# Second layer norm moved from ScalarE to VectorE, bias added by two one-row matmuls, and feed-forward weights loaded at the start of the projection stage

### Which function is being tuned?

```python
x = x + elu(attention(layernorm(x), adj) @ W_out + b_out)   # "hidden @ W_out + b_out", then elu
h = layernorm(x)                                            # (x - mean) / sqrt(var + 1e-5)
shared = relu(h @ up_w.T) ** 2 @ down_w.T                   # SHARED = 2048
routed = top-2 of 8 experts on h @ fc1_w.T, then @ fc2_w.T
x = x + routed + shared
```

### Which lines change?

The normalisation into `xn2` leaves ScalarE (scale and bias from two extra GpSimd products) and becomes one VectorE instruction that subtracts the mean and multiplies by 1/std; GpSimd keeps only the root. The bias, so far one matmul over 128 rows of which two hold its high and low part, becomes two matmuls over one row each. The five loads of `up_sb` and the first half of `down_sb`, so far issued by ScalarE between tiles 2 and 10, are issued as two at the start of the stage, ahead of its other work.

```diff
--- before.py
+++ after.py
@@ -594,9 +594,7 @@
         hn = place("hn", 28928, [2, D])
         hT = place("hT", 24832, [2, 2, KD, P], f32r)
         wo_parts = place("wo_parts", 20736, [2, KD, D], f32r)
-        bout_parts = place("bout_parts", 29952, [D], f32r)
-        bout_high = place("bout_high", 30464, [D], f32r)
-        BROWS, BLOW = 64, 32
+        bout_parts = place("bout_parts", 29952, [2, D], f32r)
         pos = place("pos", 30976, [2, D])
         neg = place("neg", 32000, [2, D])
 
@@ -607,8 +605,7 @@
         stat62 = place("stat62", 52864, [2, 6])
         mv2 = place("mv2", 52880, [T, 2])
         std2, rstd2 = place("std2", 52912, [T]), place("rstd2", 52928, [T])
-        halves = place("halves", 52944, [2])
-        minus_half, minus_one = halves[:, 0:1], halves[:, 1:2]
+        minus_half = place("minus_half", 52944, [1])
         zeros = place("zeros", 52952, [LAT])
         tri = place("tri", 52952, [P])
         corr_sb = place("corr_sb", 53080, [E])
@@ -664,7 +661,8 @@
             if t >= 2:
                 pe.wait_ge(pos_ready, t - 1)
 
-            nc.tensor.matmul(bank[2 + t % 2][:, :], ones_r, bout_parts, start=True, stop=False)
+            for a in range(2):
+                nc.tensor.matmul(bank[2 + t % 2][:, :], ones_r[0:1, :], bout_parts[0:1, a, :], start=(a == 0), stop=False)
             terms = [(k, a, b) for k in range(KD) for a, b in ((0, 0), (0, 1), (1, 0))]
             for n, (k, a, b) in enumerate(terms):
                 last = nc.tensor.matmul(bank[2 + t % 2][:, :], hT[:, t % 2, a, k, :], wo_parts[:, b, k, :],
@@ -708,7 +706,7 @@
                 sp.wait_ge(unit_in_psum, UNITS - 3)
                 sp.dma_start(wo_sb, w_out.rearrange("(k p) n -> p k n", p=P)).then_inc(wo_loaded, 16)
                 sp.dma_start(ident2, ident_in[:, :]).then_inc(c2_loaded, 16)
-                sp.dma_start(bout_sb[0:BROWS, :], b_out[None, :].to_broadcast([BROWS, D])).then_inc(c2_loaded, 16)
+                sp.dma_start(bout_sb[0:1, :], b_out[None, :]).then_inc(c2_loaded, 16)
                 sp.dma_start(gate_sb, gateT.rearrange("(k p) e -> p k e", p=P)).then_inc(c2_loaded, 16)
                 for t in range(2):
                     sp.dma_start(xr[:, t, :], x[t * P:(t + 1) * P, :]).then_inc(xr_loaded[t], 16)
@@ -781,7 +779,7 @@
                 act.wait_ge(lo_ready, H)
                 act.wait_ge(unit_in_psum, UNITS - 2)
                 nc.scalar.copy(wo_parts[:, 0, :, :], wo_sb)
-                nc.scalar.copy(bout_high[0:BROWS, :], bout_sb[0:BROWS, :]).then_inc(wo_high, 1)
+                nc.scalar.copy(bout_parts[0:1, 0, :], bout_sb[0:1, :]).then_inc(wo_high, 1)
                 act.wait_ge(wo_low, 1)
                 copy_h(act, 0)
                 copy_h(act, 1)
@@ -828,13 +826,9 @@
 
                     dve.wait_ge(wo_high, 1)
                     nc.vector.tensor_tensor(wo_parts[:, 1, :, :], wo_sb, wo_parts[:, 0, :, :].bitcast(f32), ALU.subtract)
-                    steps[0] += 1
-                    nc.vector.memset(bout_parts.bitcast(f32), 0.0).then_inc(dve_step, 1)
-                    dve.wait_ge(dve_step, steps[0])
-                    nc.vector.tensor_copy(bout_parts[0:1, :], bout_high[0:1, :].bitcast(f32))
-                    nc.vector.tensor_tensor(bout_parts[BLOW:BLOW + 1, :], bout_sb[BLOW:BLOW + 1, :],
-                                            bout_high[BLOW:BLOW + 1, :].bitcast(f32), ALU.subtract)
-                    nc.vector.tensor_scalar(ones_r, ident2, 0.0, 1.0, ALU.mult, ALU.add).then_inc(wo_low, 1)
+                    nc.vector.tensor_tensor(bout_parts[0:1, 1, :], bout_sb[0:1, :], bout_parts[0:1, 0, :].bitcast(f32),
+                                            ALU.subtract)
+                    nc.vector.tensor_scalar(ones_r[0:1, :], ident2[0:1, :], 0.0, 1.0, ALU.mult, ALU.add).then_inc(wo_low, 1)
 
                 def body(p, last=False, first=False):
                     for k in range(4):
@@ -999,7 +993,9 @@
             sp.wait_ge(x1_stored_late, 16 * (T - EARLY))
 
         def project_act(act):
+            act.dma_start(up_sb, upT.rearrange("(k p) f -> p k f", p=P)).then_inc(up_loaded, 16)
             half = FS // 2
+            act.dma_start(down_sb[:, 0:half, :], downT[0:half * P, :].rearrange("(f p) n -> p f n", p=P)).then_inc(down_loaded[0], 16)
 
             def elu_parts(t):
 
@@ -1011,13 +1007,6 @@
                 act.wait_ge(neg_step, t + 1)
                 nc.scalar.activation(neg[:, t % 2, :], neg[:, t % 2, :], ACT.Exp, scale=-1.0).then_inc(e_ready, 1)
 
-            def norm(t):
-                act.wait_ge(std2_ready, 3 * t + 3)
-                if t >= 2:
-                    act.wait_ge(xt2_in_psum, t - 1)
-                nc.scalar.activation(xn2[:, t % 2, :], x1[:, t, :], ACT.Identity, bias=std2[:, t:t + 1],
-                                     scale=rstd2[:, t:t + 1]).then_inc(xn2_ready, 1)
-
             def high_of_xt(t):
                 act.wait_ge(xt2_in_psum, t + 1)
                 nc.scalar.copy(xt[t // TT][:, 0, :, (t % TT) * P:(t % TT + 1) * P],
@@ -1027,27 +1016,17 @@
                 if 2 <= t + 1 < T:
                     copy_h(act, t + 1)
                 if t == T - 1:
-                    act.wait_ge(up_loaded, 16 * KD)
+                    act.wait_ge(up_loaded, 16)
                     act.wait_ge(x1_stored, 16 * EARLY)
                     act.wait_ge(xn2_ready, EARLY)
                     high_a(act, 0)
                     high_a(act, 1)
                 elu_parts(t)
-                if t in (2, 4, 6, 8):
-                    k = t // 2 - 1
-                    act.dma_start(up_sb[:, k, :], upT[k * P:(k + 1) * P, :]).then_inc(up_loaded, 16)
-                if t == 10:
-                    act.dma_start(down_sb[:, 0:half, :], downT[0:half * P, :].rearrange("(f p) n -> p f n", p=P)
-                                  ).then_inc(down_loaded[0], 16)
                 if t >= LAGX:
                     high_of_xt(t - LAGX)
-                if t >= 2:
-                    norm(t - 2)
             act.dma_start(down_sb[:, half:, :], downT[half * P:, :].rearrange("(f p) n -> p f n", p=P)).then_inc(down_loaded[1], 16)
-            norm(T - 2)
             relu(act, 0)
             high_of_xt(T - 3)
-            norm(T - 1)
             high_a(act, 2)
             high_b(act, 0)
             relu(act, 1)
@@ -1067,7 +1046,6 @@
             high_b(act, 2)
 
         def project_pool(pool):
-            nc.gpsimd.memset(minus_one, -1.0)
             nc.gpsimd.memset(minus_half, -0.5).then_inc(ones_ready, 1)
             pool.wait_ge(ones_ready, 2)
 
@@ -1075,10 +1053,6 @@
 
                 pool.wait_ge(var2_ready, t + 1)
                 nc.gpsimd.tensor_tensor(rstd2[:, t:t + 1], std2[:, t:t + 1], minus_half, ALU.pow).then_inc(std2_ready, 1)
-                pool.wait_ge(std2_ready, 3 * t + 1)
-                nc.gpsimd.tensor_tensor(std2[:, t:t + 1], mv2[:, t, 0:1], rstd2[:, t:t + 1], ALU.mult).then_inc(std2_ready, 1)
-                pool.wait_ge(std2_ready, 3 * t + 2)
-                nc.gpsimd.tensor_tensor(std2[:, t:t + 1], std2[:, t:t + 1], minus_one, ALU.mult).then_inc(std2_ready, 1)
 
             for t in range(T + 3):
                 if 3 <= t < T:
@@ -1103,6 +1077,13 @@
                 step(nc.vector.bn_aggr(mv2[:, t, :], stat62[:, t % 2, :]))
                 nc.vector.tensor_scalar(std2[:, t:t + 1], mv2[:, t, 1:2], EPS, None, ALU.add).then_inc(var2_ready, 1)
 
+            def norm(t):
+                dve.wait_ge(std2_ready, t + 1)
+                if t >= 2:
+                    dve.wait_ge(xt2_in_psum, t - 1)
+                nc.vector.tensor_scalar(xn2[:, t % 2, :], x1[:, t, :], mv2[:, t, 0:1], rstd2[:, t:t + 1],
+                                        ALU.subtract, ALU.mult).then_inc(xn2_ready, 1)
+
             def low_of_xt(t):
                 dve.wait_ge(xth_copied, t + 1)
                 cols = slice((t % TT) * P, (t % TT + 1) * P)
@@ -1117,11 +1098,15 @@
                     low_a(dve, 1)
                 if t >= 1:
                     residual(t - 1)
+                if t >= 2:
+                    norm(t - 2)
                 if t >= LAGX + 1:
                     low_of_xt(t - LAGX - 1)
+            norm(T - 2)
             residual(T - 1)
             low_of_xt(T - 4)
             low_a(dve, 2)
+            norm(T - 1)
             square(dve, 0)
             low_of_xt(T - 3)
             low_b(dve, 0)
```

### What does the profiler show before the change?

The page is one execution under the profiler, slowest core; times in us unless marked ns, Lnnn a source line. Parts: engine busy times, 40 slices in busy tenths (PEclk is TensorE's granted clock), DMA queues, the critical chain, the costliest instruction groups (busy, mean ns, idle before and its releaser), DMA issues.

```text
span 1055.0 us, 27201 instructions
## 1 busy us (share of the span) xinstructions
PE 996.6 (94%) x11240; PEld 886.6 (84%) x11240; DVE 800.4 (76%) x1183; ACT 677.6 (64%) x1006; POOL 257.7 (24%) x304
## 2 busy tenths in 40 slices
PE   5995889999999999999888999999999999999998
PEld 4874889999999999998667888888888878778887
DVE  6775899999999999994888333448775669875554
ACT  2658999999999898942776333344454546655441
POOL 1103014433433344353541000000065000006500
PEclk9997989999999999999999999999999999999999
DMA  8791111111111111530766000020063124453342
GB/s 302 253 299 51 42 62 44 43 42 63 42 43 59 46 42 43 197 110 19 239 229 199 1 1 1 1 80 1 26 209 115 50 80 132 125 172 103 90 131 99
DMA packets 53904, 102.58 MB, mean 97 GB/s; under 512 B 6224, under 2 KB 26320, under 8 KB 53264
## 3 DMA queue, kind: packets, MB, share of 16 engines
q1 hardware_dynamic: 47744, 82.96, 23.8%
q10 hardware_dynamic: 2976, 9.57, 2.8%
q0 software_dynamic: 3072, 8.39, 2.5%
HBM read 74.82 MB, written 26.08 MB: 96 GB/s over the span
## 4 chain that ended last, share of the span: by engine, by line
PE 44%; DVE 4%; DMA 2%; ACT 2%; issue 1%; POOL 1%; SPq 0%; DVEq 0%; ACTq 0%; POOLq 0%
PE bank L1306 16%; PE bank L1773 16%; PE bank L1850 2%; PE bank L1801 1%; PE bank L1802 1%; PE bank L1804 1%; PE bank L670 1%; DMA xs<-sorted_latent_rows 1%; DMA xr<-in_x 1%; PE bank L1758 1%; PE bank L1820 1%; PE bank L1756 1%; PE bank L1794 1%; DVE hid L1097 1%; DVE hid L1100 1%
## 5 line engine op out<-in xcount | busy, mean ns | idle before, releaser
L732 ACT ACTIVATE arena<-arena 128x1024 fp8e4<-128x1024 f32 x320 | 336.5, 1135 | 2.4 <-ACT arena L724 1.4
L962 PE MATMUL bank<-arena 128*128 128x132 f16 x4096 | 285.7, 222 | 19.0 <-DVE arena L818 7.8
L962 PEld LDWEIGHTS bank<-arena 128*128 128x128 fp8e4 x4096 | 246.6, 98 | 21.0 <-issue 8.4
L1306 PE MATMUL bank<-xt,up_parts 128*128 128x512 f32 x768 | 187.8, 394 | 2.1 <-DVE up_parts L1290 2.1
L1773 PE MATMUL bank<-down_parts,h_parts 128*128 128x512 f32 x768 | 184.4, 389 | 0.0
L966 PE MATMUL bank<-arena 128*128 128x66 f16 x4096 | 173.2, 196 | 0.0
L796 DVE TENSOR_SCALAR arena<-arena 128x1024 uint8<-128x1024 f32 x192 | 167.9, 940 | 2.5 <-DMA arena<-s_rows 2.4
L1306 PEld LDWEIGHTS bank<-xt,up_parts 128*128 128x128 f32 x768 | 143.3, 189 | 31.3 <-issue 2.1
L1773 PEld LDWEIGHTS bank<-down_parts,h_parts 128*128 128x128 f32 x768 | 144.0, 188 | 29.8
L966 PEld LDWEIGHTS bank<-arena 128*128 128x128 fp8e4 x4096 | 154.7, 98 | 0.0
L1280 DVE TENSOR_TENSOR relu_sb<-relu_sb 128x512 f32<-128x512 f32 x64 | 44.2, 691 | 119.9 <-ACT relu_sb L1255 119.8
(11 more groups left out here) (236 smaller groups left out, 1410.6 us busy)
## 6 DMA issues: line engine op xcount, KB each, us to landing
hid<-in_adjT SPq DMA_DIRECT2D x32, 512.0 KB, 6.4
arena<-s_rows SPq DMA_DIRECT2D x30, 512.0 KB, 3.6
sorted_latent_rows<-zeros SPq DMA_DIRECT2D x1, 4992.0 KB, 18.2
xs<-sorted_latent_rows SPq DMA_DIRECT2D x39, 128.0 KB, 2.1
sorted_expert_rows<-expert_y SPq DMA_DIRECT2D x39, 128.0 KB, 1.7
arena<-in_x SPq DMA_DIRECT2D x4, 1024.0 KB, 10.3
xr<-in_x SPq DMA_DIRECT2D x16, 256.0 KB, 4.5
x_rows<-hid SPq DMA_DIRECT2D x16, 256.0 KB, 4.3
```

Of the source, the lines that this page charges most:

```text
L732: last = nc.scalar.activation(m8[:, k, j, :], s1b[:, k % 2, :], ACT.Sigmoid, bias=bias_now[:, k % 2, j:j + 1], scale=STEEP, saturate=False)
L962: last = nc.tensor.matmul(o, m8[:, k, j, i * P:(i + 1) * P], vs[:, b, j, :], start=(j == 0), stop=(j == T - 1))
L1306: last = nc.tensor.matmul(bank[6 + s % 2][:, :], sa[:, s % 2, a, k, :], xt[c][:, b, k, :], start=(i == 0), stop=(i == len(mm) - 1))
```

### How fast was the old version?

| | us |
|---|---|
| median of 3 runs | 1052.79 (1052.21 to 1056.81) |
| the profiled execution's own time | 1056.81 |
| its span in the profile | 1055.0 |
| TensorE matmul busy | 996.6 (94%) |
| VectorE busy | 800.4 (76%) |
| ScalarE busy | 677.6 (64%) |
| GpSimd busy | 257.7 (24%) |
| in 497 to 569 us: TensorE, VectorE, ScalarE, GpSimd busy | 62.76, 60.91, 50.41, 31.20 of 72 |

### Faster or slower?

Change in run time: +0.61%.

The changed kernel took 1060.65 us (median of 5 runs, 1059.22 to 1062.79) against 1054.72 us (5 runs, 1052.21 to 1056.81): ratio 1.0061, 95% interval 1.0037 to 1.0086, so 0.6% slower.

A forecast was written before the change was run, and what follows sets the result against it. VectorE was taken to bind the 493 to 572 us stretch; +7.7 +0.7 +2.5 +0.5 -6.5 -2.5 -1 = +1.4 us gave 1054 us, 8 in 10 between 1047 and 1062 (faster 0.20, same 0.50, slower 0.30).

The forecast's parts named there:

- 0.7 of issue: Start of the stage: two large loads issued ahead of ScalarE's first operations put some 0.7 us on the path.
- 2.5 of collision: Early tiles: 6 MB in flight while early xr loads queue, put at 2 to 3 us net, +2.5 in the sum.
- one load that met 2 MB: Kernel before: an xr load that took 8.1 us and made VectorE wait 1.33 us; basis for pricing the early loads.
- 0.24 us per tile, mostly hidden, 0.5 us in all: TensorE: one bias matmul more per tile, 3.9 us in all, mostly in waits for hn; +0.5 us shows.
- the normalisation adds 0.48 us per tile: VectorE, the binding engine: normalisation priced from L328's 482 ns, 16 x 0.48 = 7.7 us added.
- the add's stretch under GpSimd's hn: VectorE's add (L1100): stretch of 0.73 us shrinks to 0.2 to 0.3, giving back 6 to 7 us over 14 tiles.
- hn was to start sooner: GpSimd's chain: two links removed, 0.5 us with their gaps, and the new normalisation fills the time until hn ends.
- Handover: Handover to the first up products: ScalarE no longer waits for the last norms, -1 us.
- ScalarE's relief: ScalarE loses 0.83 us per tile, recovering 2 to 3 of VectorE's 7.2 us of waits for its hT copy.
- 7.7 - 6.5 - 2.5 - 1: Normalisation's terms: VectorE work +7.7 us, shrunken add stretch -6.5, ScalarE's relief -2.5, handover to up products -1.
- the sum of +1.4 us: Whole kernel: all added and removed terms together, giving 1054 us.
- the slow case of 1061 us: GpSimd overlap unchanged or early loads stall three tiles; 7.7 us stand, about 1061 us; slower given 0.30.

### Why was the prediction right in its direction and too low in its size?

**Main cause.** The change is 0.61% (6.4 us) slower because two of its three parts cost more than the third gives. The first is the pair of large loads at the start of the stage: put alone into the kernel before, they took it from 1053.81 to 1060.34 us, and VectorE stood still for 6.41 us for a 256 KB load of residual rows issued behind them (6.58 us in the changed kernel, where that load took 12.1 us to land). The second is the bias as two one-row matmuls: the kernel with the other two parts took 1055.77 us, and adding the pair brought 1060.65 us. The normalisation on VectorE, alone, made the kernel 0.30% faster (1051.36 us).

**Early loads: forecast 3.2 us (0.7 of issue, 2.5 of collision), measured 6.4 us alone.** ScalarE's first elu operation came 1.04 us after the stage began instead of at its start, near the forecast. But the residual load of tile 2, issued 7 us after the bulk, landed after 12.1 us, and VectorE stood still for 6.58 us. The forecast had scaled this from one load that met 2 MB and cost 1.33 us. It left out two things. First, 6 MB kept the DMA engines at least 80% busy, at 230 to 450 GB/s, from 494 us until the down_sb load landed 22.7 us after its issue, so there was no quiet time for the load to land in. Second, five small loads, 4 to 64 KB each, stood ahead of it in SyncE's queue; beside the bulk the last of them took 13.0 us to land, against 3.9 us before. With those five issued later the wait fell to 3.9 us and the kernel to 1054.93 us; with the small loads in their place and only 4 MB early it fell to 4.6 us and 1055.56 us. So both share in the delay; how the rest of the 9.4 us splits between bandwidth and the turns of the two queues wasn't isolated. The Trainium skill, "DMA: Bandwidth & Descriptors", section "Queues, rings and completion order", says that each DMA engine serves in turn, packet by packet, the queues for which it has work. By that rule small packets on one queue each wait for a large packet of the other; the slow small loads agree with it (13.0 us for 19.5 KB) and do not prove it.

**Clock: no term in the forecast.** In the changed kernel TensorE had waited 3.57 us behind VectorE's standstill; in the 4 us from 516 its granted clock was 0.50, the lower of its two levels, and one projection took 4.87 us instead of 3.02. VectorE's interval there was 6.36 us instead of 4.48. Every kernel with an early load showed such a fall, and what it cost depended on the work that it met. With the loads alone, and one bias matmul over 128 rows, TensorE took 1.7 us more for a tile than in the steady stretch, VectorE waited for it, and its interval was 6.80 us instead of 4.38. With the normalisation and the loads it came while TensorE had little to do (busy for 2.15 of the 4 us at 0.50), the projection took 3.50 us and the interval stayed at 4.31. So the one-row matmuls are not needed for the fall to reach the path, and whether they made it dearer in the changed kernel is not shown. The kernel before had a like fall at its handover to the feed-forward products (an up product of 4.57 us instead of 3.01). With the bias pair alone, and with the loads alone, the same wait of 1.9 us ahead of that product brought no fall (3.01 us), so this one cannot be counted as a gain of the change.

**Bias pair: forecast 0.24 us per tile, mostly hidden, 0.5 us in all; measured 4.4 us on top of the other parts by the timed ratios (3.7 us of stage).** The step that failed is its price: it was taken as that of one more matmul over 128 rows, and the one-row form was put at nothing. From the start of the four transposes ahead of the bias to the projection TensorE needed 0.67 us before (0.35 to the bias, 0.32 behind it) and 1.19 us after (0.53 and 0.66), 0.52 us more per tile. With the same two matmuls over all 128 rows it needed 0.90 us (0.36 and 0.54), 0.23 us more, which is the forecast, and that kernel took 1056.15 us against 1055.77 with one matmul: a second matmul as such does hide. The other 0.29 us are the one-row form. The profile shows 0.37 us without a cause ahead of the projection's weight loads and 0.17 us ahead of the bias's, and both are gone with 128 rows. With the one-row matmuls TensorE needs 4.49 us per tile where VectorE needs 4.31, so it sets the pace. That gives 1.42 us over the eight intervals from tile 5 to tile 13 and 0.39 us in the next; the other 2.05 us are the interval at the low clock, which the pair need not have caused. Alone, against VectorE's 4.38 us, the pair cost 1.6 us by the timed ratio, with an interval (-0.2 to 3.5) that includes zero. The Trainium skill, "TensorEngine Tiling (Array Packing)", section "Key Properties", states that a change of tiling mode drains TensorE. If one-row weights count as another mode than 128-row ones, which no run here shows, the trace agrees, with 0.37 and 0.17 us.

**VectorE and GpSimd: the mechanism held.** The forecast was that the normalisation adds 0.48 us per tile and that the add's stretch under GpSimd's hn (0.73 us) shrinks to 0.2 to 0.3 us. With the normalisation alone moved, the stretch was 0.18 us and the interval went from 4.38 to 4.31 us. The normalisation took 0.545 us, 63 ns more than the instruction with one operation and one scalar operand per row from which it was priced; this one has two of each. But it put off the next instruction by only 0.47 us, so the forecast of 0.48 us fits. Of the 0.5 us by which hn was to start sooner, 0.26 us came: from the end of VectorE's variance instruction to hn 1.12 us passed before and 0.86 after, because GpSimd's root took 0.80 us beside the new normalisation instead of 0.55. In that kernel hn (1.05 us) starts 0.73 us ahead of the residual and so runs mostly beside VectorE instructions that read PSUM and are not stretched (0.68 us). Before, VectorE's residual (0.68 us) began just ahead of hn, hn took 1.58 us instead of 1.05, and the add (L1100) took 1.42 us, ending 0.55 us after hn; it took 0.69 us where hn had ended. The Trainium skill, "SBUF — State Buffer", section "SBUF: two separate sides", says that VectorE and GpSimd share one pair of ports as an exclusive lock, which a VectorE instruction with two SBUF inputs needs. The trace agrees: of hn and the two VectorE instructions each was held until the one before it was through.

**Handover: forecast -1 us, measured -3.2 us** of stage with the normalisation alone, between tile 13 and the fifth up product. ScalarE, free of the last normalisations, splits the up weights earlier, and TensorE's wait of 1.86 us ahead of the third up product is gone. But 1.56 us of the 3.2 are the low clock of one execution of the kernel before (4.57 us against 3.01), which leaves 1.7 us. ScalarE's relief was also seen in VectorE's waits for hT: 7.2 us before, 2.5 us with the normalisation alone. In the whole change they were 7.6 us again, as TensorE set the pace. The terms of the normalisation together were forecast as -2.3 us (7.7 - 6.5 - 2.5 - 1) and measured as -3.2 us by the timed ratio, with an interval (-4.5 to -1.7) that holds the forecast.

So the sum of +1.4 us was 5 us too low. The loads were sized 3.2 us too low (3.2 us against 6.4) and the bias pair 3.9 us (0.5 against 4.4); the normalisation gave 0.9 us more than forecast, and with the loads added it gave 1.2 us more again (the two together cost 2.0 us, not 6.4 - 3.2). Each of these is uncertain by 1.4 us or more either way. The forecast of 1054 us also counted from 1052.79 us for the kernel before, whose median in the comparison was 1054.72. The range of 1047 to 1062 us held 1060.65, and the slow case of 1061 us named beside it came within 0.4 us, but by luck: that case wanted the overlap with GpSimd unchanged or three tiles held up by the loads, and in the runs the overlap did shrink, the loads held up one tile, and the bias pair, which the case left out, made up the rest.

### To carry to other kernels

Before a bulk load is moved to the start of a stage, look at the small transfers that the stage needs within its next microseconds: what they queue behind, and how many of the DMA engines' microseconds the bulk fills. When work is taken off the engine that binds, or its stall is removed, price every instruction added to the runner-up again: 0.52 us per tile on TensorE cost 1.6 us in all, not clear of noise, while VectorE needed 4.38 us, and 4.4 us in the change, where VectorE needed 4.31. Where two profiles are compared, look first for a stretch at the low clock in either: here one made 1.6 to 2.1 us of differences of 3 to 5 us. Measure the parts of a composite change alone; here one part was 0.3% faster inside a change that was 0.6% slower.

### What was not expected of the hardware?

- With one-row weights between 128-row ones TensorE stood for 0.37 us ahead of the 128-row loads and 0.17 us ahead of the one-row loads; two matmuls over 128 rows are faster (projection 0.54 us behind the pair's start, no gap ahead) than two over one row (0.66 us, with a gap).
- A 19.5 KB load took 13.0 us to land beside 6 MB on another queue, 3.9 us before; a 256 KB load behind it took 12.1 us, and 9.4 us with no small loads ahead.
- A VectorE instruction of 512 columns per row in fp32 took 482 ns with one operation and one scalar operand per row (subtract) and 545 ns with two (subtract and multiply).
- A wait of 1.9 us on TensorE was followed by the lower clock in one of three kernels that had it at the same product (4.57 us against 3.01 and 3.01).
